# The last batch's end in two halves of its tokens, with part of its projection earlier

## The diff under test

The end of the last sequence is handled in two halves of 256 tokens (`HALVES`), each with a bank of its own for the heads (`heads_out`, `scores[0]`) and for the projection (`side`, `scores[2]`). The bias and the projection of pairs 0 and 1 of both halves move into the last period, behind the turn of unit 30. In the tail, the heads of the first half wait only for the units moved up to number 29 and come first, then pair 2's projection, the scale's turn, the heads of the second half, and pair 3's projection half by half. The product with `scale_t`, the sum and the store are split likewise; `scale_w` of the last pair is made on VectorE instead of GpSimd. Nothing else of the kernel is changed.

```diff
--- before.py
+++ after.py
@@ -376,6 +376,12 @@
             return m if layer == "a" else m + B
 
         LOW, HIGH = slice(0, FD), slice(FD, 2 * FD)
+        HALF = T // 2
+
+
+        HALVES = ((0, slice(0, HALF)), (NT // 2, slice(HALF, T)))
+        LAST_HEADS = (heads_out, scores[0])
+        LAST_WO = (side, scores[2])
 
         block = ctx.enter_context(nc.Block())
 
@@ -453,10 +459,11 @@
                 sp.dma_start(out[bass.ds(b, 1)].rearrange("b (t p) c -> p (b t) c", p=P),
                              x_all[:, bass.ds(b + B, 1), :].rearrange("p b (t c) -> p (b t) c", t=NT)
                              ).then_inc(stored, 16)
-            sp.wait_ge(f_x_done, 2 * B)
-            sp.dma_start(out[B - 1:B].rearrange("b (t p) c -> p (b t) c", p=P),
-                         x_all[:, 2 * B - 1:2 * B, :].rearrange("p b (t c) -> p (b t) c", t=NT)).then_inc(stored, 16)
-            sp.wait_ge(stored, 16 * B)
+            for g, (first, cols) in enumerate(HALVES):
+                sp.wait_ge(f_x_done, 2 * B + g)
+                sp.dma_start(out[B - 1, first * P:(first + NT // 2) * P, :].rearrange("(t p) c -> p t c", p=P),
+                             x_all[:, 2 * B - 1, cols].rearrange("p (t c) -> p t c", t=NT // 2)).then_inc(stored, 16)
+            sp.wait_ge(stored, 16 * (B + 1))
 
 
         @block.gpsimd
@@ -584,9 +591,6 @@
                         b_mask_step(m, k)
                 scale_step(n, 2)
 
-            def tail():
-                scale_step(LAST, NP - 1)
-
             for m in range(A_AHEAD):
                 a_scores_step("start", m, 0)
                 a_scores_step("start", m, 1)
@@ -604,7 +608,6 @@
                 period("loop", m + B_FROM, "b", m)
             period("loop", LAST - 1, None, 0)
             period("last", LAST, None, 0)
-            tail()
 
 
         @block.scalar
@@ -1092,8 +1095,21 @@
 
             def tail():
                 recip_step(LAST, NP - 1)
-                out_step(LAST, NP - 1)
-                wo_step("tail", None, PERIODS)
+                dve.wait_ge(recip_ready, PERIODS * NP)
+                nc.vector.tensor_tensor(
+                    scale_w[:, :, :, :],
+                    gate[:, :, FH - 2:FH].rearrange("p t (a o) -> p t a o", o=1).to_broadcast([P, NT, 2, FD]),
+                    recip[:, :, :].rearrange("p a (t o) -> p t a o", o=1).to_broadcast([P, NT, 2, FD]),
+                    ALU.mult).then_inc(scale_ready, 1)
+                dve.wait_ge(scale_t_ready, PERIODS * NP)
+                for g, (first, cols) in enumerate(HALVES):
+                    dve.wait_ge(heads_ready, PERIODS * NP + g)
+                    nc.vector.tensor_tensor(out_t[:, NP - 1, cols], LAST_HEADS[g][:, 0:HALF], scale_t[:, cols],
+                                            ALU.mult).then_inc(heads_scaled, 1)
+                for g, (first, cols) in enumerate(HALVES):
+                    dve.wait_ge(side_full, end_side + 2 + g + 1)
+                    nc.vector.tensor_tensor(x_all[:, 2 * B - 1, cols], LAST_WO[g][:, 0:HALF],
+                                            x_all[:, 2 * B - 1, cols], ALU.add).then_inc(f_x_done, 1)
 
 
             def start():
@@ -1267,9 +1283,6 @@
                 s, p = seq_of(n, pair)
                 p = int(p)
                 if c == 0:
-                    if phase == "tail":
-                        pe.wait_ge(moved, s * UNITS + PAIR * (p + 1))
-
                     if p or phase != "first":
                         pe.wait_ge(heads_scaled, s * NP + p)
                 if p == 0:
@@ -1379,6 +1392,12 @@
                     if u in MISC_SLOTS and runs(phase, MISC_SLOTS[u]):
                         misc_step(phase, n, MISC_SLOTS[u])
                     turn_step(phase, n, u)
+                    if phase == "last" and u == UNITS - 2:
+                        pe.wait_ge(f_x_done, PERIODS - 1)
+                        pe.wait_ge(gate_t_ready, PERIODS)
+                        pe.wait_ge(heads_scaled, LAST * NP + (NP - 2))
+                        for g in range(2):
+                            last_wo(g, (0, 1))
                     if u + 2 >= UNITS and phase != "last":
                         scores_step(n + 1, u + 2 - UNITS)
                     if u in WO_SLOTS and phase != "first":
@@ -1393,12 +1412,42 @@
                         for c in PV_SLOTS[u][1]:
                             pv_step(phase, n, PV_SLOTS[u][0], c)
 
+            def last_heads(g):
+
+                first, cols = HALVES[g]
+                pe.wait_ge(moved, LAST * UNITS + (UNITS - NT // 2 if g == 0 else UNITS))
+                for c in range(NT):
+                    for a in range(2):
+                        h = FH - 2 + a
+                        last = nc.tensor.matmul(LAST_HEADS[g][a * FD:(a + 1) * FD, 0:HALF],
+                                                v_sb[:, c, h * FD:(h + 1) * FD], probs_t[:, h % 4, c, cols],
+                                                start=(c == 0), stop=(c == NT - 1))
+                last.then_inc(heads_ready, 1)
+
+            def last_wo(g, pairs):
+
+
+                first, cols = HALVES[g]
+                for t in range(first, first + NT // 2):
+                    dst = tile_of(LAST_WO[g], t - first)
+                    if 0 in pairs:
+                        nc.tensor.matmul(dst, gate_t[:, t * P:(t + 1) * P], bo[:, :], start=(t == first), stop=False)
+                    for p in pairs:
+                        last = nc.tensor.matmul(dst, out_t[:, p, t * P:(t + 1) * P], wo[:, p, :],
+                                                start=False, stop=(p == NP - 1 and t > first))
+                if NP - 1 in pairs:
+                    last.then_inc(side_full, 1)
+
             def tail():
-                for c in range(NT):
-                    pv_step("tail", PERIODS, "3-", c)
+                pe.wait_ge(heads_scaled, LAST * NP + (NP - 1))
+                last_heads(0)
+                for g in range(2):
+                    last_wo(g, (NP - 2,))
                 misc_step("tail", PERIODS, "scale3-")
-                for t in range(NT):
-                    wo_step("tail", None, PERIODS, 0, t)
+                last_heads(1)
+                for g in range(2):
+                    pe.wait_ge(heads_scaled, PERIODS * NP + g)
+                    last_wo(g, (NP - 1,))
 
             pe.wait_ge(ident_done, 1)
             side_xt("start", "a", 0, 0)
```

## The program it belongs to

```
x = x + attn_a(layernorm(x))
x = x + ffn(layernorm(x))
x = x + attn_b(layernorm(x))
x = x + ffn(layernorm(x))
return x

def ffn(x):                                   # H = 8 heads of DH = 64
    s = sigmoid(x @ Ws)                       # one gate for each token and head
    scores = s where s is among its token's 3 largest, else 0
    q, k, v = heads of x @ Wq and x @ Wkv
    attn = softmax(einsum('bhid,bhjd->bhij', q * DH**-0.5, k))
    out = einsum('bhij,bhjd->bhid', attn, v)
    proj = einsum('bhtd,hde->bhte', out, Wo) + bo
    return einsum('bhte,bth->bte', proj, scores)
```

## Where the time went without the edit

| What | Value |
|---|---|
| median of 3 runs (lowest, highest) | 1265.4 us (1265.3, 1266.94) |
| the profiled execution's own time | 1268.3 us |
| its span in the trace | 1266.6 us |
| TensorE busy, share of the span | 1118.8 us, 88% |
| VectorE, ScalarE, GpSimd busy | 889.5, 842.5, 441.2 us |
| mean granted TensorE clock | 0.96 |
| last store: start of its issue, issue, issue to landing | 1263.86 us, 0.41 us, 2.3 us |

### One profiled run, no edit

The page is one execution under the profiler, slowest core; times in us unless marked ns, Lnnn a source line. Parts: engine busy times, 40 slices in busy tenths (PEclk is TensorE's granted clock), DMA queues, the critical chain, the costliest instruction groups (busy, mean ns, idle before and its releaser), DMA issues.

```text
span 1266.6 us, 21241 instructions
## 1 busy us (share of the span) xinstructions
PE 1118.8 (88%) x6552; PEld 783.9 (62%) x6552; DVE 889.5 (70%) x1662; ACT 842.5 (67%) x1989; POOL 441.2 (35%) x280
## 2 busy tenths in 40 slices
PE   2126899898999989899999999999999999999997
PEld 1124567566656756666676666766676676667674
DVE  6997988979788888975665566665655665565542
ACT  1104777676767777686776768677777777677774
POOL 7662847657473756711111111111111111111100
PEclk7556999999999999999999999999999999999999
DMA  3003323232333223223332333233332322333330
GB/s 116 0 0 84 84 61 81 68 83 50 74 83 83 66 58 83 66 65 78 84 72 58 77 83 77 56 83 91 76 70 70 83 72 60 91 84 92 84 92 9
DMA packets 56942, 90.07 MB, mean 71 GB/s; under 512 B 8648, under 2 KB 14800, under 8 KB 56912
## 3 DMA queue, kind: packets, MB, share of 16 engines
q1 hardware_dynamic: 56912, 89.70, 30.2%
HBM read 3.68 MB, written 2.10 MB: 5 GB/s over the span
## 4 chain that ended last, share of the span: by engine, by line
PE 67%; DVE 19%; ACT 6%; issue 6%; DVEq 0%; DMA 0%; POOL 0%; SPq 0%; ACTq 0%; POOLq 0%
PE heads_out L1279 17%; PE turned L1261 13%; PE scores L1253 8%; PE scores L1254 7%; DVE s_o L953 4%; PE misc L1207 4%; PE misc L1209 3%; PE misc L1208 3%; PE side L1315 3%; DVE neg_max L865 3%; ACT probs L659 3%; DVE a_s L918 2%; DVE f_xn L812 2%; PE side L1292 2%; PE misc L1231 1%
## 5 line engine op out<-in xcount | busy, mean ns | idle before, releaser
L865 DVE TENSOR_REDUCE neg_max<-scores 128x1 f32<-128x512 f32 x512 | 347.4, 681 | 268.4 <-PE scores L1254 267.5
L659 ACT ACTIVATE probs<-scores,neg_max 128x512 f32<-128x512 f32 x512 | 355.8, 695 | 101.3 <-DVE neg_max L865 99.5
L665 ACT ACTIVATE probs_t<-turned 128x512 f32<-128x512 f32 x512 | 308.1, 602 | 146.2 <-PE turned L1261 145.0
L1261 PE MATMUL turned<-ident,probs 128*128 128x128 f32 x2048 | 309.7, 274 | 16.1 <-ACT probs L659 15.7
L1261 PEld LDWEIGHTS turned<-ident,probs 128*128 128x128 f32 x2048 | 248.1, 141 | 80.5 <-ACT probs L659 31.6
L1253 PE MATMUL scores<-k_lo,q_rows 128*128 128x512 f32 x512 | 256.5, 501 | 5.8 <-DMA k_twice<-k_hi 5.8
L1279 PE MATMUL heads_out<-probs_t,v_sb 128*64 128x512 f32 x1024 | 236.7, 605 | 0.7 <-ACT probs_t L665 0.7
L531 POOL TENSOR_TENSOR scale_w<-gate,recip 128x512 f32<-128x512 f32 x64 | 67.1, 1048 | 423.6 <-DVE recip L870 423.6
L1254 PE MATMUL scores<-k_twice,q_rows 128*128 128x512 f32 x512 | 203.5, 398 | 0.0
L1279 PEld LDWEIGHTS heads_out<-probs_t,v_sb 128*64 128x64 f32 x1024 | 68.4, 138 | 128.8 <-issue 127.9
L404 POOL TENSOR_TENSOR a_prod<-a_p,s_qkv 128x2048 f32<-128x2048 f32 x27 | 124.7, 4617 | 57.5 <-ACT a_p L685 27.2
(11 more groups left out here) (149 smaller groups left out, 1507.5 us busy)
## 6 DMA issues: line engine op xcount, KB each, us to landing
q_rows<-q_hi SPq DMA_DIRECT2D x128, 256.0 KB, 3.8
k_twice<-k_hi SPq DMA_DIRECT2D x256, 128.0 KB, 2.9
q_rows<-q_lo SPq DMA_DIRECT2D x128, 128.0 KB, 3.7
out_dram<-x_all SPq DMA_DIRECT2D x8, 256.0 KB, 2.4
probs_t<-in_L_ffn_Wkv_dram SPq DMA_DIRECT2D x1, 512.0 KB
x_all<-in_L_attn_a_x_dram SPq DMA_DIRECT2D x1, 256.0 KB, 2.7
probs_t<-in_L_ffn_Wq_dram SPq DMA_DIRECT2D x1, 256.0 KB
wo<-in_L_ffn_Wo_dram SPq DMA_DIRECT2D x1, 256.0 KB
```

The source lines that it names most:

```text
L659: nc.scalar.activation(probs[:, u % 4, :], scores[u % 3][:, :], ACT.Exp, bias=neg_max[:, u:u + 1], accum_out=row_sum[:, u:u + 1]).then_inc ...
L665: nc.scalar.activation(probs_t[:, h % 4, :, t * P:(t + 1) * P], turned[u % 2][:, :].rearrange("p (c q) -> p c q", c=NT), ACT.Copy)\
L865: nc.vector.tensor_reduce(neg_max[:, u:u + 1], scores[u % 3][:, :], AX.X, ALU.max, negate=True)\
L1261: last = nc.tensor.transpose(tile_of(turned[u % 2], c), probs[:, u % 4, c * P:(c + 1) * P], ident[:, :])
```

## Expected

The prediction took TensorE's order to bound the kernel where the change acts. Its tail terms, added from 1248.6 us, ended the sum at 1258.8 instead of 1263.83: 5.0 off 1265.4, forecast 1260.4 us, range 1259.0 to 1262.6.

## On the chip

New time over old: 0.9967, so close to no change.

The changed kernel takes 1261.63 us (median of 7 runs, 1261.43 to 1263.06) against 1265.3 us of before, measured again beside it (7 runs, 1264.03 to 1267.1). The ratio is 0.9967, 95% interval 0.9957 to 0.9977: 3.7 us faster, about 2.9 to 5.4 as 1265.3 times the interval.

A forecast was written before the change was run, and what follows sets the result against it.

The forecast's parts named there:

- The moved work: Behind unit 30's turn: 24 of the 40 bias and projection instructions fill TensorE's gap, about 2.8 us.
- VectorE's product of the second half: In the tail, after the scale turn: half of 0.70 us with its fixed part, about 0.4 us.
- half of pair 3's projection: In the tail: of pair 3's 0.9 us projection only the second half follows the last product, counted as 0.5 us.
- The heads: Behind unit 31's turn, in two halves with the clock held: 3.58 us.
- The two turns: In the tail: unit 31's turn at 0.67 us and the scale turn at 0.66 us.
- hand-overs: Between the steps of the tail's chain: some 0.3 us in all.
- the time that it was subtracted from: End of the old kernel's last sum, read as 1263.83 us, against 1258.8 us forecast after the change.
- the clock's fall in the last heads: Old kernel's last pair: granted clock 0.50 for 3.40 us, so heads take 5.31 us instead of 3.58.
- The sum of 5.0: Whole kernel: 5.0 us off 1265.4, from the last sum ending at 1258.8 instead of 1263.83.
- the 1262 that the prediction gave for a fall in the changed kernel: Changed tail: if the clock falls anyway, its 1.7 us stay and the time is near 1262 us.
- The store was taken as unchanged: Kernel's end: the store still pays issue and about 2.3 us of landing; a smaller second half may give back a little.
- The way to slower: Tail: half clock costs 2.8 us more, halves 1.5, a store 2.5, against 5.0, giving 1267; slower had chance 0.02.

## Looking back

### Why the prediction was right in direction and range, and too large in size

**Main cause of the outcome.** The change takes 3.2 us of TensorE's waiting for ScalarE and VectorE out of the last stretch, where the old kernel did the whole width at each step, and 0.3 out of the last sum. The store ends 0.4 sooner in the span, but most of that comes back outside it. The waits stand in the chain of a second trace of the unchanged kernel, at full clock in the tail like the trace of the changed kernel (start us, length us, engine, tile, line):

```profile
1248.52 0.67 PE turned L1261 x4
1249.19 0.02 issue
1249.21 0.61 ACT probs_t L665
1249.82 0.04 issue
1249.86 3.65 PE heads_out L1279 x16
1253.52 0.60 PE misc L1231 x4
1254.12 0.02 issue
1254.14 0.61 ACT scale_t L636
...
1254.84 0.70 DVE out_t L876
1255.54 0.14 issue
1255.68 0.46 PE side L1290 x2
...
1260.42 0.69 DVE x_all L880
```

Unit 30's turn ends at 1247.53 there and at 1247.26 in the changed kernel. Counted from that end, the ledger is:

| Term | before | after | off |
|---|---|---|---|
| TensorE idle ahead of unit 31's turn (us) | 0.99 | 0 | 0.99 |
| TensorE idle ahead of the last heads | 0.67 | 0 | 0.67 |
| TensorE idle between the scale's turn and the projection | 1.56 | 0 | 1.56 |
| last sum | 0.69 | 0.42 | 0.27 |
| end of the sum to the end of the span | 2.79 | 2.35 | 0.44 |
| sum | | | 3.93 |

The tail is 16.37 us in the one and 12.44 in the other, 3.93 apart; TensorE's own work in it is the same, 9.6 to 9.7 us. The two executions' own times, 1265.59 and 1261.75, are 3.84 apart: the 3.93, with 0.27 ahead of unit 30's turn, less 0.36 that the changed kernel spends more outside the span. The medians moved by 3.7 us, 1265.3 to 1261.63. Timed executions with the same mean granted clock of 0.962 differ by 3.8 (1265.4, median of 12 of before; 1261.57, median of 6 of after; timed in different sessions).

**The chain after the change was forecast right in its total, and partly by luck in its pieces.** The prediction added the pieces from unit 30's turn to the end of the sum to 10.2 us; they took 10.09. The moved work was put at 2.8 and took 2.68, and no other engine's end hung on unit 31's turn coming later. But it let the line pass through VectorE's product of the second half, 0.4, and then half of pair 3's projection, 0.5. In the trace that product lies behind TensorE, and the line is TensorE's projection of both halves, 0.64 and 0.61. The heads took 3.76 instead of 3.58 and pair 2's projection 1.09 instead of 0.9. The two turns, 0.44 each instead of 0.67 and 0.66, and 0.02 of hand-overs instead of 0.3 made up for it.

**The step that failed is the time that it was subtracted from.** The prediction took the old sum's end, 1263.83, from the one trace at hand and so counted the clock's fall in the last heads, 5.31 us where 3.58 is the price, as 1.7 us that each execution pays. The second trace of the same kernel, with the same idle times, has 3.65 us there and a tail 1.64 us shorter. With only the idle stretches ahead of the last heads filled by useless TensorE work (busy for 2.24 of 2.35 us) the kernel took 1266.51 us against 1266.5: nothing came back in the median. The median that the change was measured against, 1265.3, is that of the executions at the mean clock of the second trace, 1265.4, so most likely it held no such fall to give back. The sum of 5.0 holds 1.7 that this median execution didn't have to lose; the 3.3 that are left stand against 3.5 up to the end of the sum in the two traces at full clock.

The Trainium skill ("TensorE: Matmul & The Clock Gate", section "Part 1: The HAM clock gate") says that the clock has two levels and follows how busy the engine was of late. The two levels agree with the windows here, 0.50 and 1.00 in the last heads. That the same idle time was followed once by the lower one and once not shows that one trace can't tell what the typical execution pays. What decides it stays open.

**The prediction's warning in the trace.** The profiled execution's own time, 1268.3 us, stood 3.0 us above the median, and above all three timed runs. Behind the first 160 us, in which both traces of this kernel have stretches at 0.50, it has two falls of the clock, one in the tail and one between 370 and 380 us. The second trace has neither: it is 1.64 us shorter in the tail and 1.06 ahead of it (unit 30's turn ends at 1247.53 instead of 1248.59). The 3.0 us stood in the table before the result was known, and the range was widened for a fall in the kernel after, not for its absence from before. The measured 1261.63 lies near the 1262 that the prediction gave for a fall in the changed kernel, whose trace has none there. That the range held it is in this respect luck.

**The store was taken as unchanged, with a little to gain.** It gave 0.44 in the span: the last transfer of half the size, 128 KB, landed 1.9 us after its issue, the whole one 2.3. The Trainium skill ("DMA: Bandwidth & Descriptors", section "Anatomy of one DMA — SWDGE (gpsimd) path") gives about 2.0 us of fixed cost, whatever the size, for a transfer issued by GpSimd. These stores are issued by SyncE, and the 1.9 lies below that figure. If the 0.4 follows the bytes, halving the last transfer once more would bring some 0.2 us (an estimate from the two rows), which no run here tried.

Most of the 0.44 isn't in the timed result. In the 44 timed runs of before with a span on record, 1.7 to 1.8 us lie outside it; in the 18 of the two kernels with halves, the changed one and the one whose moved work was put back, it is 2.0 to 2.1. With the work moved to unit 30 alone, and the store whole, it stays at 1.7 to 1.8. That the second store is the reason is likely but not shown, since no run cuts the store alone.

**Which part brought what.** With only the work moved to unit 30, and the tail whole, the tail was 15.10 us, 1.27 off; with only the halves 13.59, 2.78 off; together 3.93, close to their sum of 4.05. Timed, the two alone gave ratios of 0.9982 [0.9973, 0.9991] and 0.9973 [0.9964, 0.9982]. So two thirds come from cutting the end in halves, which puts ScalarE's copy and VectorE's product of one half behind the heads of the other. That `scale_w` is made on VectorE counts for nothing: it is ready at 1249.15 and read from 1253.07 on, and GpSimd's would take 0.36 us longer (1.05 instead of 0.69).

**The way to slower didn't come.** It took the moved work at half clock, halves at a whole operation's price and a second store waiting for the first. The moved work ran at 1.00, a half cost 0.42 of 0.69, and both stores' issues lay within 0.99 us, from 1256.79, the second right behind the second sum.

**Left open.** How often an execution of before pays the fall in the tail isn't known: one of its two traces shows it. Whether the changed kernel, which has no idle time left there, is safe from it isn't shown either; one of its 7 timed runs took 1263.06 us at a mean clock of 0.961, the other six 1261.43 to 1261.75 at 0.962, so its clock was lower somewhere.

### What to carry to other kernels

Before a trace is used as the "before" of a subtraction, compare its own time with the median: where it is above by about what one clock fall costs, take the fall out of the sum, or price the change twice. At a kernel's end, where no next period fills the waits, cut the last work in halves, so that the other engines' steps for one half lie behind the slowest engine's work for the other, and bring work that is ready earlier into a gap that is there anyway. A gap filled with work only to hold the clock brought nothing in the median here; filled with work of the tail, it brought 1.3 us. And compare the run's own time with the span: here 0.44 us won at the last store stood against 0.36 us more outside it.

### What the runs showed of the hardware

The granted clock fell for single stretches at places that differ between executions of the same program. The last heads had 0.50 (1.2 GHz) in one trace of before and 1.00 in the other, after the same 0.66 us of work in 2.30. The stretch from 370 to 380 us, far from the change, shows the same, in the first and in the second trace of before (busy us and instructions of PE, PEld, DVE, ACT, POOL; granted clock; DMA share; GB/s; the means of the clock over the whole spans are 0.960 and 0.962):

```profile
370.00:380.00 10.00, 8.37 (x35) 3.61 (x34) 7.24 (x10) 5.07 (x13) 6.72 (x3) 0.83 0.23 52
```

```profile
370.00:380.00 10.00, 8.37 (x48) 4.54 (x47) 8.73 (x13) 5.94 (x14) 7.29 (x3) 1.00 0.23 52
```

TensorE is as busy in both, 8.37 of 10 us, but does 35 instructions in the one and 48 in the other. Before's times spread from 1264.5 to 1269.26 us in 33 runs, by more than the 3.7 us that the change brings; its 12 executions with a mean clock of 0.962 lie between 1264.5 and 1265.57.
